# Two expert layers routed and scattered by pairs of batches, their down product with the relu values as stationary side, and a tail in another order

**Profile.** One profiled execution on the slowest core, in us unless ns is written; L12 is line 12 of the kernel. 1 busy time (PEld: TensorE's weight loads), 2 busy tenths in 40 slices (PEclk: granted clock), 3 DMA queues, 4 the chain that ended last, 5 costly groups with the idle time before them and its releaser, 6 DMA issues. The chain is left out here.

```text
span 2260.1 us, 63541 instructions
## 1 busy us (share of the span) xinstructions
PE 1780.7 (79%) x26584; PEld 1047.6 (46%) x26584; DVE 1426.0 (63%) x2477; ACT 1030.7 (46%) x1789; POOL 872.1 (39%) x894
## 2 busy tenths in 40 slices
PE   6999999975386368998998898899753862779886
PEld 1222222224275136776777677677642751324332
DVE  3888888834142278887888888888341421467774
ACT  3687787861032143444434444443210320666654
POOL 2444444401412355565655655655014123011110
PEclk8899999996698679999999999999966985889998
DMA  4000000011121100000000000000101211000000
GB/s 173 7 1 1 2 1 2 1 38 42 51 56 47 28 1 18 21 18 8 22 23 8 18 20 20 9 22 22 54 36 50 56 47 28 1 0 5 10 5 19
DMA packets 38104, 55.92 MB, mean 25 GB/s; under 512 B 9040, under 2 KB 31696, under 8 KB 37328
## 3 DMA queue, kind: packets, MB, share of 16 engines
q1 hardware_dynamic: 30576, 34.25, 4.8%
q0 software_dynamic: 7264, 17.84, 2.8%
HBM read 25.84 MB, written 15.73 MB: 18 GB/s over the span
## 5 line engine op out<-in xcount | busy, mean ns | idle before, releaser
L1052 DVE TENSOR_REDUCE work<-psum 128x1 f32<-128x512 f32 x512 | 325.5, 685 | 68.1 <-PE psum L890 55.5
L983 ACT ACTIVATE work<-psum 128x512 f32<-128x512 f32 x512 | 277.8, 597 | 90.4 <-PE psum L901 78.7
L890 PE MATMUL psum<-work 32*128 32x512 bf16 x1024 | 197.8, 394 | 13.2 <-POOL work L832 6.0
L901 PE MATMUL psum<-work 32*128 32x512 bf16 x1024 | 200.3, 384 | 8.6 <-ACT work L983 8.5
L1515 ACT ACTIVATE work<-psum 128x512 f32<-128x512 f32 x128 | 76.5, 597 | 248.6 <-PE psum L1274 248.5
L1625 POOL TENSOR_TENSOR work<-work,w 128x512 f32<-128x512 f32 x128 | 139.9, 1093 | 118.6 <-DVE work L1704 113.1
L1274 PE MATMUL psum<-xn,w 128*128 128x256 f32 x512 | 151.6, 422 | 32.8 <-DVE work L1708 23.4
L1635 POOL TENSOR_TENSOR work<-work 64x512 f32<-64x512 f32 x128 | 162.5, 1270 | 21.3 <-PE psum L1296 13.5
L913 PE MATMUL psum<-work 128*32 128x512 f32 x1024 | 137.2, 608 | 4.9 <-ACT work L983 4.9
L2040 POOL DMA_INDIRECT moe_in<-rs,work x64 | 62.8, 981 | 193.7 <-DVE work L2174 174.8
L890 PEld LDWEIGHTS psum<-work 32*128 32x128 bf16 x1024 | 44.9, 92 | 193.3 <-DVE work L1052 115.7
(11 more groups left out here) (317 smaller groups left out, 4043.0 us busy)
## 6 DMA issues: line engine op xcount, KB each, us to landing
sq<-work SPq DMA_DIRECT2D x320, 32.0 KB
work<-expert_w SPq DMA_DIRECT2D x2, 4120.0 KB, 12.9
work<-moe_in SPq DMA_DIRECT2D x48, 128.0 KB, 2.4
moe_out<-work POOLq DMA_DIRECT2D x48, 128.0 KB, 2.5
w<-weights SPq DMA_DIRECT2D x1, 3421.0 KB, 11.6
moe_in<-sq POOLq DMA_DIRECT2D x6, 512.0 KB, 7.5
x<-x_in SPq DMA_DIRECT2D x1, 2048.0 KB, 7.9
out<-x SPq DMA_DIRECT2D x8, 256.0 KB, 2.0
```

The source lines that it names most:

```text
L890: mm = pe.matmul(bank_of("max", n), qop[rows(r), Q % QBUF, part, qt * P:(qt + 1) * P], kop[rows(r), Q // KV % 2, part, :], start=part == 0 ...
L901: mm = pe.matmul(bank_of("exp", n), kop[rows(r), Q // KV % 2, part, kt * P:(kt + 1) * P], qop[rows(r), Q % QBUF, part, :], start=part == 0 ...
L983: act.activation(E[:, kt % 2, r, :], bank_of("exp", n), ACT.Exp).then_inc(exped, 1)
L1052: dve.tensor_reduce(mx[:, Q % 2, qt, r:r + 1], bank_of("max", n), AX.X, ALU.max).then_inc(maxed, 1)
```

**Old kernel.**

| What | Value |
|---|---|
| time, median of 3 runs | 2261.56 us (2258.54 to 2261.78) |
| the profiled execution: its own time, its span | 2261.74 us, 2260.1 us |
| busy share of the span: PE, DVE, ACT, POOL | 79%, 63%, 46%, 39% |
| 560 to 600 us, the scatter of the first expert layer: PE busy, POOL busy | 0.00 us, 29.53 us |
| 620 to 640 us, its loop: PE, DVE, ACT busy | 17.89, 8.13, 6.56 us |
| 1920 to 2260 us, the tail: PE, DVE, ACT busy | 278.56, 216.12, 199.73 us |
| one DVE operation of the routing on 256 elements, on 8 | 424 ns, 166 ns |

**Reference program.**

```python
# expert layer: x = x + moe(layernorm(x)), twice
logits = x @ gate_w + gate_b;  scores = softmax(logits)
topk_s, topk_i = top_k(scores, 2)              # 8 experts
dispatch = sum over k of onehot(topk_i) * topk_s
for i in range(8):                             # a later expert overwrites an earlier one
    wi = dispatch[:, i:i+1]
    h = relu(x * wi @ w1[i] + b1[i])           # 128 -> 512
    y = h @ w2[i] + b2[i]                      # 512 -> 128
    out = where(wi > 0, y, out)
# last stage: state space layer with an inner layernorm, gated FFN,
# time mixing (log-space weighted sums, a quotient), gated FFN
```

**Change tried.** In an expert layer the routing runs once per pair of batches, on 64 elements per operation instead of 256. Each expert has 4096 rows of its own in the table, with a row count carried from pair to pair, so a pair can be scattered before the next is routed; the loads find their tiles by an offset read from SBUF. The whole table, 16 MB, is cleared by SyncE instead of 3 MB by GpSimd. In the loop the relu values are the stationary side of the down product: its result has tokens on the partitions, VectorE adds the bias from PSUM into the tile that is stored, and the turn back and two steps of ScalarE are gone. The next tiles are loaded, turned and staged an iteration ahead. In the tail the logarithm and the quotient of the time mixing move to the next round, and the second half of the state space layer moves ahead.

```diff
@@ expert layer, SyncE
+        def load(tile, u):
+            at_row = sp.value_load(source[0:1, bass.ds(tile, 1)], min_val=0, max_val=E * N - R)
+            sp.dma_start(tile_in[:, u, :].rearrange("p (m f) -> p m f", m=2),
+                         s.moe_in[bass.ds(at_row, R), :].rearrange("(m p) f -> p m f", p=P)).then_inc(loaded[u], 16)
...
             for u in range(2):
-                sp.wait_ge(turned, ONE + t)
-                sp.dma_start(tile_in[:, u, :].rearrange("p (m f) -> p m f", m=2),
-                             s.moe_in[bass.ds(t * R + u * R, R), :].rearrange("(m p) f -> p m f", p=P)).then_inc(loaded[u], 16)
+                sp.wait_ge(turned, ONE + t + (u + 1))
+                load(t + (u + 2), u)
@@ expert layer, TensorE
+        def variances(p):
+            pe.wait_ge(s.squared, ONE + first_pair + p + 1)
+            if p:
+                pe.wait_ge(s.logged, ONE + first_pair + p)
...
+        centers(0)
+        centers(1)
+        variances(0)
+        variances(1)
+        centers(2)
+        gates(0)
+        centers(3)
+        variances(2)
+        gates(1)
+        variances(3)
+        tokens(0)
+        pe.wait_ge(constants, ONE + 2)
+        ranks(0)
+        gates(2)
+        tokens(1)
+        ranks(1)
...
             for u in range(2):
-                pe.wait_ge(y_ready, ONE + t)
-                for c in range(MC):
-                    pe.wait_ge(h_act if c < 2 else h_dve, ONE + t * 2 + (2 * u + 1 + c % 2))
-                    mm = pe.matmul(s.bank(6 + u)[:, 0:R], own[:, u, (MC + c) * P:(MC + c + 1) * P], h[:, u, c, :],
-                                   start=c == 0, stop=c == MC - 1)
+                pe.wait_ge(loaded[u], ONE + pair * 16 + 32)
+                turn(u)
+            for u in range(2):
+                pe.wait_ge(out_ready, ONE + t)
+                pe.wait_ge(h_act, ONE + t * 2 + (2 * u + 2))
+                pe.wait_ge(h_dve, ONE + t * 2 + (2 * u + 2))
+                for m in range(2):
+                    for c in range(MC):
+                        mm = pe.matmul(s.bank(6 + u)[:, m * P:(m + 1) * P], h[:, u, c, m * P:(m + 1) * P],
+                                       own[:, u, (MC + c) * P:(MC + c + 1) * P], start=c == 0, stop=c == MC - 1)
                 mm.then_inc(down_ready, 1)
-            for u in range(2):
-                pe.wait_ge(yt_ready, ONE + t + (u + 2))
-                for m in range(2):
-                    mm = pe.transpose(s.bank(6 + u)[:, R + m * P:R + (m + 1) * P], yt[:, u, m * P:(m + 1) * P], s.ident)
-                mm.then_inc(back_ready, 1)
@@ expert layer, GpSimd
-        pool.wait_ge(rows_ready, ONE + 1)
-        pool.wait_ge(s.zero_rows, 16)
-        for i in range(TOK):
-            pool.wait_ge(tokens_scaled, ONE + i // 4 + 1)
...
+        pool.wait_ge(s.zero_rows, 16 * ZERO_DMAS)
+        for p in range(PAIRS):
+            pool.wait_ge(rows_ready, ONE + p + 1)
+            for i in range(p * TP, (p + 1) * TP):
+                pool.wait_ge(tokens_scaled, ONE + i // 4 + 1)
...
@@ expert layer, ScalarE
+        squares(0)
+        squares(1)
+        roots(0)
+        roots(1)
+        squares(2)
+        exponentials(0)
+        squares(3)
+        roots(2)
+        roots(3)
+        exponentials(1)
...
@@ expert layer, VectorE
+        product(0)
+        product(1)
+        route(0)
+        product(2)
+        product(3)
+        scale_tokens(0)
+        rows(0)
+        for p in range(1, PAIRS):
+            route(p)
+            scale_tokens(p)
+            rows(p)
...
+            for u in range(2):
+                dve.wait_ge(turned, ONE + t + (u + 3))
+                dve.tensor_copy(xt[:, u, :], s.bank(u)[:, 0:R]).then_inc(xt_ready, 1)
+            for u in range(2):
+                dve.wait_ge(down_ready, ONE + t + (u + 1))
+                dve.wait_ge(out_free, ONE + t)
+                dve.tensor_tensor(tile_out[:, u, :].rearrange("p (m f) -> p m f", m=2),
+                                  s.bank(6 + u)[:, 0:R].rearrange("p (m f) -> p m f", m=2),
+                                  own[:, u, B2:B2 + P].unsqueeze(1).to_broadcast([P, 2, P]), ALU.add).then_inc(out_ready, 1)
+                dve.wait_ge(out_ready, ONE + t + (u + 1))
+                stage(t + (u + 2), u)
@@ clearing of the table
+            for n in range(ZERO_DMAS):
+                sp.dma_start(s.moe_in[8 * P * n:8 * P * (n + 1), :].rearrange("(m p) f -> p m f", p=P),
+                             zeros).then_inc(s.zero_rows, 16)
@@ tail, ScalarE
-            if rnd:
-                act.preload_act_table_set("natural_log_exp_and_others")
...
+            if live(rnd, OUT):
+                invert(rnd - OUT)
             act.preload_act_table_set("silu_and_others")
...
             if on[FFN2]:
-                silu(FFN2, b[FFN2])
+                silu(FFN2, b[FFN2], range(1))
+            if on[SSM]:
+                square2(b[SSM])
+            if on[FFN2]:
+                silu(FFN2, b[FFN2], range(1, HC))
             act.preload_act_table_set("natural_log_exp_and_others")
+            if on[SSM]:
+                roots2(b[SSM])
             if on[RWKV]:
                 weights(b[RWKV])
-            if on[SSM]:
-                square2(b[SSM])
-                roots2(b[SSM])
-            if on[RWKV]:
-                invert(b[RWKV])
@@ tail, VectorE
             if live(rnd, OUT):
-                add_wkv(rnd - OUT)
+                quotient(rnd - OUT)
...
-            if on[RWKV]:
-                sums(b[RWKV])
+            if on[SSM]:
+                add_ssm(b[SSM])
             if on[FFN1]:
                 add_down(FFN1, b[FFN1])
             if on[RWKV]:
+                sums(b[RWKV])
                 numerator(b[RWKV])
-            if on[SSM]:
-                add_ssm(b[SSM])
-            if on[RWKV]:
-                quotient(b[RWKV])
```

More of the change, by code:

```diff
@@ L218, in uses @@
                 order.append(("pre", b[SSM]))
[L219 to L222, removed]
+            for c in range(HC):
+                if on(FFN2):
+                    order += [(what, FFN2, b[FFN2], c) for what in ("gate", "up")]
+                if on(SSM) and c < 2:
+                    order.append((("post", "variance2")[c], b[SSM]))
             if on(FFN1):
                 order.append(("down", FFN1, b[FFN1]))
-            if on(SSM):
-                order.append(("variance2", b[SSM]))
             if on(FFN2):
@@ L322, in variance2, with gates_and_ups @@
             pe.matmul(bank, s.avg, r2, start=True, stop=True).then_inc(var2_ready, 1)
-        def gates_and_ups(layer, b):
+        def gates_and_ups(layer, b, parts=range(HC)):
             pe.wait_ge(normed[layer], ONE + b + 1)
-            for c in range(HC):
+            for c in parts:
                 pe.matmul(take("gate", layer, b, c), s.wgate[:, P * c:P * c + P], xn[layer],
@@ L426, in keep_gates, with silu @@
             act.activation(bx, bank[64:64 + S, :], ACT.Identity, bias=half_b[2], scale=0.5).then_inc(bx_kept, 1)
-        def silu(layer, b):
-            for c in range(HC):
+        def silu(layer, b, parts=range(HC)):
+            for c in parts:
                 act.wait_ge(gate_ready[layer], ONE + HC * b + c + 1)
@@ L1936, in moe_layer @@
     tile_e = lambda a: a.rearrange("p (i e) -> p i e", e=E)
-    score, t0, t1, first, chosen = (tile_e(f32(TOK * E)) for _ in range(5))
+    score, t0, t1, first = (tile_e(f32(TP * E)) for _ in range(4))
+    chosen = tile_e(f32(TOK * E))
+    chosen_of = lambda p: chosen[:, p * TP:(p + 1) * TP, :]
     chosen_b = f32(TOK * E // 2).bitcast(BF16)
     before_b, ones_b = f32(P // 2).bitcast(BF16), f32(P // 2).bitcast(BF16)
-    restart, total, upto = f32(E * TOK), f32(E * TOK), f32(E * TOK)
-    best, weight, row_f, row = f32(TOK), f32(TOK), f32(TOK), f32(TOK).bitcast(I32)
@@ L1952, in moe_layer @@
-    totals = tile_e(s.bank(4)[:, TOK * E:2 * TOK * E])
-    token_bank = lambda b: s.bank((0, 1, 2, 3, 5, 6, 7, 0)[b])
-    start_counters(nc, counters + [down_ready, yt_ready])
+    by_expert = lambda a: a.rearrange("p (e i) -> p e i", e=E)
+    restart, total, upto = (by_expert(f32(E * (TP + 1))) for _ in range(3))
+    flat = lambda a: a.rearrange("p e i -> p (e i)")
+    best, weight, row_f = f32(TP), f32(TOK), f32(TOK)
+    row, row_back = f32(TOK).bitcast(I32), f32(TOK).bitcast(I32)
+    ones_e, base, carry, count, tiles, tiles_upto, first_row = (f32(E) for _ in range(7))
@@ new lines, in moe_layer @@
+    filled = f32(E * MOST)
+    past, past_tiles = f32(TILES * E), f32(TILES * E)
+    owner_f, own_first, offset_f = f32(TILES), f32(TILES), f32(TILES)
+    owner, source = f32(TILES).bitcast(I32), f32(TILES).bitcast(I32)
+    t_all = tile_e(f32(TOK * E))
+    adjust, row_all = f32(E), f32(TOK)
+    assert at[0] <= s.work.shape[1]
+    wide = lambda a: a.unsqueeze(2).to_broadcast([P, TP, E])
+    each = lambda a: a.unsqueeze(1).to_broadcast([P, TP, E])
+    both = lambda a: a.rearrange("p u t -> p (u t)")
@@ L1956, in moe_layer @@
```

(214 more changed lines are left out.)

165 lines of the change are left out of this document (57 added, 108 removed).

**Outcome.** Run time went down by 3.6%.

The changed kernel takes 2176.24 us (median of 4 runs, 2171.66 to 2185.48) against 2260.05 us of the kernel before on the same chip: ratio 0.9636, 95% interval 0.9611 to 0.9662, or 84 us less. The profiled execution took 2185.48 us, the longest of the four, with a span of 2183.8 us.

A forecast was written before the change was run, and what follows sets the result against it. In the expert layers VectorE, GpSimd and TensorE were taken to bound the kernel in turn. Scatter -36, loop +12, tail -20 and zeroing +2 sum to -42 us, giving 2219 us, range 2186 to 2248.

The forecast's parts named there:

- the loop: Expert loop: four turns back go, but the down product's short passes cost more; 12 us lost over 24 iterations.
- the scatter's earlier start: Expert layers: first scatter near 539 us instead of 557.7, taking 18 us off each layer, 36 us in all.
- the tail: Tail: state-space sum comes ahead of the weighted sums and a table load per round goes; 20 us gained.
- after the last normalisation and a short chain: Expert layer, before the scatters: the point at which the first scatter was expected to start, near 539 us.
- the train of 32 scatters: GpSimd in each expert layer: the scatters were expected to remain a train of 40 us.
- a pair is routed faster than its scatters are issued: Expert-layer routing: VectorE needs some 9.5 us per pair, just under the 10 us of eight scatters.
- the short passes: Down product in the expert loop: 32 passes at 0.17 us cost 5.4 instead of 3.6 us; iteration about 0.5 us longer.
- a short pass can't be shorter than its load: Down product: the weight load, 190 ns before, put at 0.14 to 0.19 us, sets the least time of a pass.
- The wait named: Tail: TensorE waits for the sum of the state-space layer; the new order, with a table load saved, counted 20 us.
- The zeroing of 16 MB: Beside the first expert layer: the larger clearing of the table may cost 2 us.
- The danger named: Expert loop: short passes over 0.2 us and new staging waits add 3 us per iteration, 72 us; slower overall 0.08.

**Why the forecast of faster was right, and its size by half too small.**

The forecast was 2219 us, 42 us less than before, in the range 2186 to 2248; measured were 2176 us, 84 us less. Most of the miss is the loop, forecast 12 us longer and measured 20 us shorter in the two layers; the scatter's earlier start brought 17 us more than forecast, the tail 7 us less.

**The main cause.** The scatter of a layer starts 26 us earlier, because the first pair of batches is scattered while the others are routed: it begins 29.3 us after the layer's first product instead of 55.6. With the scatter alone held back until all pairs were routed, the time was 2227.98 instead of 2176.24 us: 51.7 of the 84 us. Loop and tail, which that run kept changed, stand for the rest, about 20 and 12 us by their stages.

**The start of the scatter was put at 539 us and 18 us per layer earlier; it came at 529.1 us, 26.3 us earlier per layer counted from the layer's first product.** The mechanism was right and the size was off. The step that failed is where the normalisation was thought to end: the forecast had the scatter start at 539 us, "after the last normalisation and a short chain", and so kept the 13.9 us in which VectorE stood idle, up to 538.3 us. The trace of before has the normalisation end at 524.4 us, and the 13.9 us behind it were a wait for the logits. TensorE's row ahead of that stretch and in it (columns: length, busy us of PE, PEld, DVE, ACT and POOL with instructions, granted clock, DMA share, GB/s):

```profile
520.00:524.40 4.40, 0.44 (x2) 0.00 (x0) 2.45 (x2) 3.02 (x3) 0.00 (x0) 0.82 0.00 0
524.40:538.30 13.90, 13.87 (x65) 13.87 (x66) 0.01 (x1) 0.00 (x0) 0.00 (x0) 0.50 0.00 0
```

Sixty-four passes took 0.22 us each at half the clock, 1.2 GHz. The change moves the first logits between the products of the normalisation, and the same view of the changed kernel shows the first sixteen:

```profile
512.80:514.70 1.90, 1.90 (x18) 1.84 (x17) 1.23 (x1) 1.12 (x2) 0.00 (x0) 1.00 0.00 0
```

The sixteen took 1.85 us, 0.116 us each at the full 2.4 GHz, and VectorE's 0.5 us wait is all that is left. With these products in it the normalisation is 25.5 us long instead of 22.3, and the chain behind it 3.8 us, which makes the 29.3 us. The second pair's logits, too, took 1.85 us inside the normalisation. Those of the third and the fourth pair run at the lower clock again, 3.55 us each, hidden under the scatter:

```profile
528.34 3.55 PE L2017 MATMUL psum<-w,xn 128*128 128x8 f32 x16 [4.73 <-DVE work L2258]
...
538.02 3.55 PE L2017 MATMUL psum<-w,xn 128*128 128x8 f32 x16 [3.45 <-DVE work L2258]
```

That the train of 32 scatters stays 40 us long, and that a pair is routed faster than its scatters are issued, came as forecast: 9.4 us from one pair's rows to the next (547.1 to 556.5 us) against 8 x 1.26 us.

**In the loop the short passes were put at 0.17 us and the iteration at 0.5 us longer; a short pass took 0.117 us and the iteration was 0.93 us shorter.** The step that failed: "a short pass can't be shorter than its load", with the 190 ns mean of a weight load as the measure. That mean is the stay of one load, not the interval between two; in the changed kernel 319 loads of 192 ns were 36.4 us busy, 0.114 us each. Thirty-two short passes then cost 3.7 us against 3.6 us of the sixteen long ones; they had been put at 5.4 us, and these 1.7 us are more than the 1.4 us by which the iteration was missed. The row that the forecast used could not tell, as its loads came 0.226 us apart, one for each long pass: 140 loads were 26.6 us busy, 0.190 us each, the same as their mean. The loads of the logits, in the same trace of before, 515 to 545 us, could:

```profile
L1979 PEld LDWEIGHTS psum<-w,xn x64: 286/333/333, 524.4 to 537.8; 128*128 128x128 f32 x64
```

Sixty-four loads of 333 ns (the median, at half the clock) lie within 13.9 us, 0.22 us each. A lower limit there may be all the same: a pass of 8 columns with a load of its own took 0.116 us at the full clock, as long as one of 128. What sets it no run separates.

The Trainium skill, "TensorE: Matmul & The Clock Gate", section "Architectural detail: the array is 16× 32×32, not 1× 128×128", says that TensorE's queue can pull weight loads ahead of products that still run. This trace agrees: from 590 to 670 us products were busy for 74.0 and weight loads for 66.6 of the 80 us, so that at least 60.6 of the 66.6 us of loads ran beside products:

```profile
590.00:670.00 80.00, 74.00 (x503) 66.58 (x502) 45.27 (x95) 15.24 (x37) 18.64 (x19) 1.00 0.20 61
```

With the product put back to long passes and no turn back, the loop's length changed by 0.3 and 1.5 us per layer: the swap itself neither costs nor brings much. What it brings is that the turn back isn't needed. With four turns put back on TensorE alone the loop grew by 4.8 us per layer, half of its gain of 10 us. The other half is not isolated by a run. TensorE's idle time in the loop is of the right size for it. In the kernel before, 620 to 700 us, it waited 3.1 us for ScalarE ahead of the turn back and 4.7 us for the tile's copy (L2009), and stood idle for 1.1 us ahead of the turn of a tile (L2001):

```profile
L2009 PE MATMUL psum<-work 128*128 128x256 f32 x128 | 29.5, 384 | 4.7 <-DVE work L2198 4.7
...
L2001 PE MATMUL psum<-w,work 128*128 128x128 f32 x33 | 5.5, 287 | 1.1
```

Together 4.7 + 3.1 + 1.1 = 8.9 us in 80 us became 6.0 us, 5.8 of them for staged weights, which is 0.42 us less per iteration or 4.6 us in the loop.

**The tail was put at 20 us and gave 12.** The step that failed: the forecast counted the wait that goes and not those that come. The wait named, of the centering product for the state-space sum, fell from 24.8 to 2.2 us. But the output product of the time mixing now waits 14.7 us for the quotient in the last rounds, and the state-space layer's first product 11.3 us for normalised values, where it waited 3.4 us before. The row of that wait, and that of the whole tail, in the kernel before:

```profile
PE psum L305 <- DVE work L547: 3.4, 3, 2.3
```

```profile
1913.10:2260.10 347.00, 282.72 (x577) 112.82 (x577) 217.66 (x287) 202.29 (x274) 48.22 (x32) 0.90 0.02 7
```

TensorE's idle time in the tail is 64.3 us before and 60.5 us after, its busy time 282.7 and 273.9 us: the larger part of the gain is busy time. A pass of the centering product took 754 ns in the mean before and 615 ns after:

```profile
L294 PE MATMUL psum<-x,w 128*128 128x512 f32 x64 | 40.8, 754 | 31.4 <-DVE x L631 24.8 <-DVE x L624 6.5
```

```profile
L293 PE MATMUL psum<-x,w 128*128 128x512 f32 x64 | 31.5, 615 | 2.8 <-DVE x L635 2.2 <-DVE x L628 0.6
```

In the kernel before the named wait, and the idle time just ahead of it, was followed by passes at a lower clock. Here four of them took 3.78 us, at a granted clock of 0.65:

```profile
2022.55 3.78 PE L294 MATMUL psum<-x,w 128*128 128x512 f32 x4 [3.74 <-DVE x L631]
```

```profile
2014.00:2022.50 8.50, 2.81 (x5) 0.49 (x4) 8.29 (x10) 4.95 (x7) 4.88 (x3) 0.73 0.00 0
2022.50:2030.50 8.00, 7.95 (x12) 3.45 (x13) 1.29 (x2) 3.55 (x6) 0.00 (x0) 0.65 0.00 0
```

In the changed kernel eight passes, without a wait ahead of them, took 3.60 us, at a granted clock of 1.00:

```profile
1985.33 3.60 PE L293 MATMUL psum<-x,w 128*128 128x512 f32 x8
```

```profile
1985.00:2001.00 16.00, 13.01 (x31) 5.36 (x30) 14.78 (x18) 11.86 (x18) 4.97 (x3) 1.00 0.05 17
```

With the old order of the tail put back the stage was 346.5 us against 334.4, the whole program 7 us longer. What the ten table loads that go are worth no run separates.

**The zeroing of 16 MB was put at 2 us and cost nothing that shows:** the first expert layer began at 499.8 us instead of 502.1.

**The danger named, iterations 3 us longer through new waits on staging,** did not come: the up product waits for staged weights 0.6 us per iteration (5.8 us in 80), less than the old loop's waits together.

Added up by stages: 2 x 26.3 for the scatter's start, 2 x 10 for the loop, 12 for the tail make 85 us, and 84 were measured. That the two agree so closely is in part luck: the stages are of single executions.

**What to carry to other kernels.**

Where a chain of one engine (routing) precedes a train of another (scatters), splitting the work so that the first part of the train can start is worth most of the chain (here 26 of the 33 us of logits and routing), as long as a part is ready before the train has used up the one ahead (9.4 against 10.1 us here). The chain includes what feeds it: read each idle stretch ahead of it to its releaser before calling it part of another stage. Don't take the mean of a weight load, or of a product, as its cost in a stream: divide the group's busy time by its count, and do it for a group in which they follow each other as closely as in the stream to come. And when an order is changed to remove a wait, ask what now stands last in the order and count the wait it gets, and look at the clock of the products behind either wait.

**What the hardware showed that was not expected.**

Sixty-four passes of the logits behind the normalisation ran at a granted clock of 0.50 for 13.9 us, although TensorE's row shows 13.87 us of them busy, and took 0.22 us each; the same passes between the normalisation's products took 0.116 us at a clock of 1.00. Ahead of the slow stretch TensorE had been busy for 0.44 of 4.4 us, waiting for VectorE.

At a granted clock of 1.00 a pass with a weight load of its own took 0.116 us with 8 columns and 0.117 us with 128; with 256 columns it took 0.226 us.

The unchanged third layer took 854.9 to 869.7 us in six executions, at a mean granted clock of 0.97 in the shortest and 0.95 in the longest. The other stages whose code two of the changed kernels share differ by at most 3 us between their traces. Why this one varies was not tried.
